# A graph kernel's second layer: two of three accumulating matmuls made one of 258 columns, for two of four row blocks

## The chip, the cores and the metric

The kernel runs on one core of one Trainium2 chip. The metric is the device time in microseconds of one execution. Every time below is of this one core; the profile is of one execution.

## The reference, cut to what matters

Two graph layers over N = 8192 nodes with 128 features and an 8192 x 8192 mask `adj`. The first is additive attention, the second a cosine attention; in each, masked weights are applied to all nodes' features.

```python
h = relu(layernorm(x));  x = x + elu(softmax(where(adj > 0, leaky(wh1 + wh2.T), NEG)) @ wh)     # layer 1
h = relu(layernorm(x))                                                                         # layer 2
Qn = cos_normalize(h @ Wq.T);  Kn = cos_normalize(h @ Wk.T)
att = softmax(where(adj > 0, Kn @ Qn.T, NEG), axis=1)
prop = att @ h
x = x + 0.5 * (mask * prop + (1 - mask) * h) + 0.5 * h          # mask: the row has a neighbour
```

The change touches `att @ h` of the second layer and the addition behind it.

## The kernel before

All engines' programs are written out by hand, one block for each engine, and kept together by counting semaphores. `x`, `h` and the results lie as 64 tiles of 128 nodes by 128 features.

**Precision by halves.** Large products run in fp16, each operand as a high and a low half: high by high, high by low, low by high, in this order (`parts`, three matmuls with one accumulator). In layer 1 (`chunk` in the tensor block, line 993) the values lie in `v2`, whose tile j takes 260 fp16 words: 129 of the high half (the features and a column of ones, which sums the weights), one unused, and the low half from word 130. In layer 2 the values lie in `u_buf`, 258 words (`UW`) to a tile: words 0 to 127 the high half, 128 and 129 ones, 130 to 257 the low half.

**Layer 2** goes over 16 chunks of 512 result rows (`i`), each of 4 row blocks of 128 (`it`), and in each chunk over 16 units of 4 value tiles (`n`, ring slot `k`). A unit passes through these steps:

- PE, `scores` (line 1059): 12 matmuls of 512 columns into banks 0 to 3, in two halves.
- ACT, `exps` (line 535): the exponential of each half, from the banks into the ring.
- DVE, `mask` (line 846): times the mask, which SP's queue has loaded.
- ACT, `high_part` (line 541): the fp16 high half of the weights.
- DVE, `low_part` (line 851): the low half.
- PE, `values` (line 1076), three units later (`LAG`): 4 value tiles x 4 row blocks x 3 matmuls = 48 matmuls of 129, 128 and 129 columns. The weights are the stationary operand, the values the moving one.

PE's order is scores of unit n, then values of unit n - 3. Scores wait for the exponential that frees the banks, values for the low half.

**The accumulators** of a chunk are two banks, 4 and 5 or 6 and 7 by the chunk's parity; each holds two row blocks of 129 columns (`acc1`), the second right behind the first. `start` is set on the first matmul in each bank alone.

**The chunk's epilogue** lies between units of the next chunk: `factors` on DVE (0.5 / sum from column 128 of each row block), `quotient` on ACT (line 550, reads the 128 columns of each row block times its factor into `e_t`), `kept` on DVE (line 878, four operations of 128x128), `total` on DVE (line 885, `e_y + e_t`), and the store on ACT's queue. For the last chunk it stands bare behind the last matmul.

Of the kernel before, what the change touches and what calls it, by code (L numbers as in the profile page):

```python
# [21 lines left out]
ALU = mybir.AluOpType  # L22
# [3 lines left out]
N, D, P = 8192, 128, 128  # L26
# [13 lines left out]
IT1 = IW // P  # L40
G1 = T // (STEP // IW) // RING
VW = D + 2
UW = 2 * D + 2
# [13 lines left out]

LN = ("diff", "total", "m2", "dsq", "between", "var", "rstd", "nbias")
EPI0 = ("den", "neg", "elu", "x1", "stats") + LN + ("hi", "lo")
EPI1 = ("some", "max", "recip", "scale", "keep", "kept", "y")  # L60


def graph_layers(nc, x, adj, w, wt, a, wqk, out):
    ctx = ExitStack()
    with ctx:
        def sb(name, shape, dt=F32):
            return ctx.enter_context(nc.sbuf_tensor(name, shape, dt))

        def sem(name):
            return ctx.enter_context(nc.semaphore(name))  # L70
# [22 lines left out]
        den = sb("den", [P, 4, IT0])  # L93
# [7 lines left out]
        u_buf = sb("u_buf", [P, T, UW], F16)  # L101
        hl_buf = sb("hl_buf", [P, 2, RING, STEP], F16)
# [26 lines left out]
        e_y = r_ring[:, 1, IW:2 * IW]  # L129

        bank = ctx.enter_context(nc.psum_tensor("bank", [P, 8, 512], F32))
# [58 lines left out]
        s_fv = sem("epilogue1_vector")  # L190
# [21 lines left out]
            return bank[:, 4 + i, :]  # L212

        def acc1(par, it):
            return bank[:, 4 + 2 * par + it // 2, (it % 2) * (D + 1):(it % 2 + 1) * (D + 1)]

        def slot(k, dt=F32):

# [132 lines left out]
        def _(act):  # L351
# [191 lines left out]
            def epilogue1(i, par):  # L543

                at = lambda step: len(EPI1) * i + EPI1.index(step) + 1

                def quotient():
                    act.wait_ge(s_fv, at("scale"))
                    for it in range(IT1):
                        ins = nc.scalar.activation(e_t[:, it * P:(it + 1) * P], acc1(par, it)[:, 0:D], ACT.Copy,  # L550
                                                   scale=den[:, 3, it:it + 1])
                    ins.then_inc(s_ofree, 1)

                def store():
                    act.wait_ge(s_fv, at("y"))
                    act.dma_start(out[:, bass.ds(i * IW, IW)], e_y).then_inc(s_out, 16)

                return quotient, store
# [36 lines left out]
        def _(dve):  # L595
            V = nc.vector
# [257 lines left out]
            def epilogue1(i, par):  # L854

                at = lambda step: len(EPI1) * i + EPI1.index(step) + 1
                s = bank[:, 4 + 2 * par:6 + 2 * par, 0:2 * (D + 1)].rearrange("p b (n c) -> p b n c", n=2)[:, :, :, D]
                c4 = lambda row: den[:, row, 0:IT1]
                c22 = lambda row: c4(row).rearrange("p (b n) -> p b n", b=2)

                def factors():
                    dve.wait_ge(s_pv, RING * G1 * (i + 1))
                    V.tensor_scalar(c22(1), s, 0.0, 0.5, ALU.is_gt, ALU.mult).then_inc(s_fv, 1)
                    V.tensor_scalar(c22(0), s, TINY, None, ALU.max).then_inc(s_fv, 1)
                    dve.wait_ge(s_fv, at("max"))
                    V.reciprocal(c4(2), c4(0)).then_inc(s_fv, 1)
                    dve.wait_ge(s_fv, at("recip"))
                    V.tensor_tensor(c4(3), c4(2), c4(1), ALU.mult).then_inc(s_fv, 1)  # L868
                    V.tensor_scalar(c4(0), c4(1), -1.0, 1.0, ALU.mult, ALU.add).then_inc(s_fv, 1)

                def kept():
                    dve.wait_ge(s_fv, at("keep"))
                    dve.wait_ge(s_fin, 32 * (i + 1))
                    if not (isinstance(i, int) and i == 0):
                        dve.wait_ge(s_out, 16 * i)
                    for it in range(IT1):
                        f = slice(it * P, (it + 1) * P)
                        ins = V.scalar_tensor_tensor(e_y[:, f], e_h[:, f], den[:, 0, it:it + 1], e_x1[:, f],
                                                     ALU.mult, ALU.add)
                    ins.then_inc(s_fv, 1)  # L880

                def total():
                    dve.wait_ge(s_fv, at("kept"))
                    dve.wait_ge(s_ofree, i + 1)
                    V.tensor_tensor(e_y, e_y, e_t, ALU.add).then_inc(s_fv, 1)

                return factors, kept, total

            def chunk1(i, par):
                first = isinstance(i, int) and i == 0  # L890
                parts = {}
                if not first:
                    factors, kept, total = epilogue1(i - 1, 1 - par)
                    parts = {(0, 3): factors, (1, 1): kept, (1, 3): total}

                for g in range(G1):
                    for k in range(RING):
                        turn = G1 * i + g
                        n = RING * turn + k
                        mask(n, k, turn)  # L900
                        if first and g == k == 0:
                            low(NI - 1)
                        else:
                            low_part(n - 1, (k - 1) % RING)
                        if isinstance(g, int) and (g, k) in parts:
                            parts[g, k]()
# [3 lines left out]
            for part in epilogue1(NI - 1, 1):  # L910
                part()
# [3 lines left out]
        def _(pe):  # L915
            mm = nc.tensor.matmul
# [33 lines left out]
            with pe.Fori(0, T // 8 - 2) as gg:  # L950
# [9 lines left out]
               start=True, stop=True).then_inc(s_vsum, 1)  # L960
# [7 lines left out]
            parts = ((0, 0), (0, 1), (1, 0))  # L968
# [94 lines left out]
            def values(i, q, k, par, head=False, tail=False):  # L1063

                n = RING * G1 * i + q


                pe.wait_ge(s_pl, n + 1)
                for m in range(4):
                    j = 4 * q + m  # L1070
                    for it in range(IT1):
                        f = slice(m * IW + it * P, m * IW + (it + 1) * P)
                        for ps, us in parts:
                            o = acc1(par, it)[:, 0:D + 1 - us]
                            v = u_buf[:, bass.ds(j, 1), us * (D + 2):us * (D + 2) + D + 1 - us]
                            ins = mm(o, hl_buf[:, ps, k, f], v.rearrange("p o c -> p (o c)"),  # L1076
                                     start=head and m == 0 and it % 2 == 0 and (ps, us) == (0, 0),
                                     stop=tail and m == 3 and (ps, us) == (1, 0), skip_group_check=True)
                ins.then_inc(s_pv, 1)

            def chunk1(i, par):

                first = isinstance(i, int) and i == 0
                for k in range(RING):
                    if first and k == 3:
                        pe.wait_ge(s_lo, 2 * NI)
                    if not (first and k == 0):
                        scores(i, 0, k, False)
                    if k >= LAG:
                        values(i, k - LAG, k - LAG, par, head=(k == LAG))  # L1090
                    elif not first:
                        values(i - 1, RING * G1 - LAG + k, RING - LAG + k, 1 - par, tail=(k == LAG - 1))
                with pe.Fori(0, G1 - 1) as h:
                    for k in range(RING):
                        scores(i, h + 1, k, False)
                        values(i, RING * h + k + RING - LAG, (k - LAG) % RING, par)
# [40 lines left out]
```

## Time and profile before

| | us |
|---|---|
| median of 3 runs (2218.17 to 2219.93) | 2218.35 |
| the profiled execution | 2218.35 |
| its span | 2216.6 |
| PE busy | 2164.0 (98%) |
| DVE busy | 1978.9 (89%) |
| ACT busy | 1641.7 (74%) |

An engine's busy time counts its records from start to end; PE's records overlap, as its matmuls are pipelined, so that the distance between two starts is what a matmul takes of the engine. PEld is the loading of weights, beside the matmuls. L12 means line 12. "Idle before" names how long an engine stood still and what released it.

### The profile page before, as it was taken

The numbers are of one execution on the slowest core, as the hardware profiler recorded it, in microseconds if no ns is written. First come the engines' busy times: TensorE is split into PE (matmuls) and PEld (weight loads), VectorE is DVE, ScalarE is ACT, GpSimd is POOL, SyncE is SP. The second block draws the span as 40 slices with busy tenths as digits, with TensorE's granted clock in tenths as the row PEclk, the third lists the DMA queues.
The fourth block names the chain that finished last, engine by engine and source line by source line (L and its number), as shares of the span: only waits on it lengthen the run. The fifth ranks groups of instructions, "written<-read, shape, count | busy, mean of one in ns | idle before, by whom it ended". The sixth has DMA issues, their size and how long they took to land.

```text
span 2216.6 us, 66895 instructions
## 1 busy us (share of the span) xinstructions
PE 2164.0 (98%) x28181; PEld 1781.4 (80%) x28181; DVE 1978.9 (89%) x1685; ACT 1641.7 (74%) x1446; POOL 1.4 (0%) x9
## 2 busy tenths in 40 slices
PE   5999999999999979999999999999999999999998
PEld 4999999999999966777777777777777777777776
DVE  7999999999999799888888888888888888888887
ACT  5777778878788667777777777777777777777776
POOL 0000000000000000000000000000000000000000
PEclk9999999999999999999999999999999999999999
DMA  6899999999999824565565665665665555656653
GB/s 251 308 367 396 392 401 398 400 404 396 397 404 388 351 76 162 191 217 195 208 219 191 215 212 195 218 206 202 210 200 214 205 202 211 211 203 205 219 194 114
DMA packets 153490, 573.37 MB, mean 259 GB/s; under 512 B 9888, under 2 KB 10336, under 8 KB 152928
## 3 DMA queue, kind: packets, MB, share of 16 engines
q1 hardware_dynamic: 144096, 549.78, 67.8%
q10 hardware_dynamic: 9216, 20.98, 2.4%
q8 instruction: 140, 2.29, 0.4%
q14 instruction: 38, 0.31, 0.0%
HBM read 558.11 MB, written 12.62 MB: 257 GB/s over the span
## 4 chain that ended last, share of the span: by engine, by line
PE 88%; DVE 7%; issue 4%; ACT 1%; DMA 0%; DVEq 0%; POOL 0%; ACTq 0%; POOLq 0%
PE bank L1076 31%; PE bank L1059 30%; PE bank L993 26%; DVE ring L788 4%; DVE hl_buf L813 1%; DVE hl_buf L714 0%; DVE norm L802 0%; DVE v_buf L820 0%; DVE q_buf L820 0%; PE bank L1020 0%; ACT hl_buf L419 0%; ACT ring L535 0%; DMA r_ring<-a_rows 0%; DVE stats L749 0%; DVE norm L810 0%
## 5 line engine op out<-in xcount | busy, mean ns | idle before, releaser
L535 ACT ACTIVATE ring<-bank 128x1024 f32<-128x1024 f32 x512 | 523.7, 1023 | 358.5 <-PE bank L1059 358.3
L1076 PEld LDWEIGHTS bank<-u_buf,hl_buf 128*128 128x128 f16 x12288 | 721.5, 97 | 60.1 <-DVE hl_buf L851 0.3
L846 DVE SCALAR_TENSOR_TENSOR ring<-ring 128x2048 f32<-128x2048 int32 x256 | 586.8, 2292 | 176.5 <-ACT ring L535 176.5
L1076 PE MATMUL bank<-u_buf,hl_buf 128*128 (+2 forms) x12288 | 742.3, 220 | 0.2 <-DVE hl_buf L851 0.2
L993 PE MATMUL bank<-v_buf,ring 128*128 128x129 f16 (+1 forms) x12288 | 713.1, 220 | 8.3 <-DVE ring L788 7.7
L993 PEld LDWEIGHTS bank<-v_buf,ring 128*128 128x128 f16 x12288 | 708.2, 98 | 13.3 <-issue 12.4
L1059 PE MATMUL bank<-v_buf,q_buf 128*128 128x512 f16 x3072 | 704.9, 379 | 2.3 <-ACT ring L535 1.3
L788 DVE SCALAR_TENSOR_TENSOR ring<-r_ring,th_word,ring 128x1024 f32<-128x1024 f32 x512 | 620.8, 1283 | 25.2 <-ACT ring L471 22.3
L851 DVE TENSOR_TENSOR hl_buf<-ring,hl_buf 128x2048 f16<-128x2048 f32 x256 | 584.8, 2285 | 0.0
L471 ACT ACTIVATE ring<-ring 128x2048 f32<-128x2048 int32 x256 | 481.1, 1907 | 94.1 <-DMA ring<-adj 90.5
L1059 PEld LDWEIGHTS bank<-v_buf,q_buf 128*128 (+1 forms) x3072 | 290.0, 98 | 305.4 <-issue 2.5
L541 ACT ACTIVATE hl_buf<-ring 128x2048 f16<-128x2048 f32 x256 | 487.1, 1903 | 0.6 <-DVE ring L846 0.6
L1020 PE MATMUL bank<-wqk_sb,hl_buf 128*128 128x256 f32 x128 | 33.2, 405 | 12.1 <-DVE hl_buf L813 11.7
L1020 PEld LDWEIGHTS bank<-wqk_sb,hl_buf 128*128 128x128 f32 x128 | 23.9, 197 | 18.3 <-ACT hl_buf L477 7.4
L445 ACT ACTIVATE hl_buf<-q_buf,nbias,rstd 128x128 f32<-128x128 f32 x64 | 25.8, 483 | 8.5 <-DVE nbias L617 8.5
L925 PE MATMUL bank<-ident,hl_buf 128*128 128x128 f32 x128 | 20.6, 289 | 9.7 <-DVE hl_buf L626 9.6
L401 ACT ACTIVATE v_buf<-hl_buf 128x516 f16<-128x516 f32 x16 | 10.2, 641 | 25.9 <-DVE hl_buf L714 25.9
L419 ACT ACTIVATE hl_buf<-bank,den 128x128 f32<-128x128 f32 x64 | 17.3, 381 | 12.7 <-DVE den L731 12.7
L925 PEld LDWEIGHTS bank<-ident,hl_buf 128*128 128x128 f32 x128 | 15.6, 148 | 13.5 <-DVE hl_buf L626 8.2
L550 ACT ACTIVATE r_ring<-bank,den 128x128 f32<-128x128 f32 x64 | 18.1, 371 | 6.7 <-DVE den L868 6.7
L1031 PE MATMUL bank<-ident,hl_buf 128*128 128x128 f32 x128 | 17.3, 278 | 4.1 <-DVE v_buf L820 4.0
L491 ACT ACTIVATE hl_buf<-bank 128x1024 f32<-128x1024 f32 x16 | 16.4, 1024 | 6.5 <-PE bank L1020 6.5
(102 smaller groups left out, 399.0 us busy)
## 6 DMA issues: line engine op xcount, KB each, us to landing
ring<-adj SPq DMA_DIRECT2D x512, 1024.0 KB, 5.4
r_ring<-a_rows SPq DMA_DIRECT2D x8, 512.0 KB, 7.3
x_dram<-q_buf ACTq DMA_DIRECT2D x8, 512.0 KB, 7.4
h_dram<-hl_buf ACTq DMA_DIRECT2D x8, 512.0 KB, 7.3
hl_buf<-h_dram SPq DMA_DIRECT2D x16, 256.0 KB, 2.7
r_ring<-x_dram ACTq DMA_DIRECT2D x16, 256.0 KB, 3.9
r_ring<-h_dram ACTq DMA_DIRECT2D x16, 256.0 KB, 4.1
out<-r_ring ACTq DMA_DIRECT2D x16, 256.0 KB, 3.9
```

Of the source, the lines that this page charges most:

```text
L445: ins = nc.scalar.activation(h_buf[:, it * P:(it + 1) * P], xs[:, bass.ds(c * C0 + it * P, P)], ACT.Relu, bias=nbias[:, it:it + 1], scale= ...
L471: nc.scalar.activation(slot(k), slot(k, I32), ACT.Sign).then_inc(s_sg, 1)
L535: nc.scalar.activation(p_ring[:, k, hf * 1024:(hf + 1) * 1024], bank[:, 2 * hf:2 * hf + 2, :].rearrange("p b n -> p (b n)"), ACT.Exp, scal ...
L541: nc.scalar.activation(hl_buf[:, 0, k, :], p_ring[:, k, :], ACT.Copy).then_inc(s_ph, 1)
L788: ins = V.scalar_tensor_tensor(half, r_ring[:, par, :].rearrange("p (b n) -> p b n", b=2), th_word[:, 2 * u + jj:2 * u + jj + 1], half, AL ...
L846: V.scalar_tensor_tensor(p_ring[:, k, :], adj_ring[:, k, :], 0.0, p_ring[:, k, :], ALU.is_gt, ALU.mult).then_inc(s_m, 1)
L851: V.tensor_tensor(hl_buf[:, 1, k, :], p_ring[:, k, :], hl_buf[:, 0, k, :], ALU.subtract).then_inc(s_pl, 1)
L925: ins = nc.tensor.transpose(dst[:, f], src[:, f], ident[:, :])
L993: ins = mm(acc0(par, it), weights0(k, ps)[:, it // 4, jj, f], v2[:, bass.ds((2 * j + us) * VW, D + 1)], start=False, stop=False, skip_grou ...
L1020: ins = mm(qk_banks(r)[:, k * 2 * D:(k + 1) * 2 * D], ht_ring[:, r, k * P:(k + 1) * P], wqk_sb[:, :], start=True, stop=True)
L1059: ins = mm(bank[:, 2 * hf + m, :], q_buf[:, qs, bass.ds(j * P, P)], k_buf[:, ks, bass.ds(i * IW, IW)], start=(x == 0), stop=(x == 2))
L1076: ins = mm(o, hl_buf[:, ps, k, f], v.rearrange("p o c -> p (o c)"), start=head and m == 0 and it % 2 == 0 and (ps, us) == (0, 0), stop=tai ...
```

## The change

In `values`, the row blocks 0 and 2 (the first of each bank) now take high weights by high and by low values in one matmul: the moving operand is the whole tile of `u_buf`, 258 columns, and the accumulator the first 258 columns of the bank (`acc1_wide`): the high product and the sums in columns 0 to 128, a second sum in 129, the high-by-low product in 130 to 257. Low weights by high values remain as a second matmul, on columns 0 to 128. The row blocks 1 and 3 keep their three matmuls, with an accumulator that begins at column 258 in place of 129. In `total`, DVE adds the 128 separate columns, times the factor, for both row blocks, and waits for that ("lows") ahead of the addition there was.

```diff
-EPI1 = ("some", "max", "recip", "scale", "keep", "kept", "y")
+EPI1 = ("some", "max", "recip", "scale", "keep", "kept", "lows", "y")
...
         def acc1(par, it):
-            return bank[:, 4 + 2 * par + it // 2, (it % 2) * (D + 1):(it % 2 + 1) * (D + 1)]
+            return bank[:, 4 + 2 * par + it // 2, (it % 2) * UW:(it % 2) * UW + D + 1]
+
+        def acc1_wide(par, it):
+            return bank[:, 4 + 2 * par + it // 2, 0:UW]
...
-                s = bank[:, 4 + 2 * par:6 + 2 * par, 0:2 * (D + 1)].rearrange("p b (n c) -> p b n c", n=2)[:, :, :, D]
+                s = bank[:, 4 + 2 * par:6 + 2 * par, D:D + UW + 1:UW]
...
                     dve.wait_ge(s_ofree, i + 1)
+                    for it in range(0, IT1, 2):
+                        f = slice(it * P, (it + 1) * P)
+                        ins = V.scalar_tensor_tensor(e_y[:, f], acc1_wide(par, it)[:, D + 2:UW], den[:, 3, it:it + 1],
+                                                     e_y[:, f], ALU.mult, ALU.add)
+                    ins.then_inc(s_fv, 1)
+                    dve.wait_ge(s_fv, at("lows"))
                     V.tensor_tensor(e_y, e_y, e_t, ALU.add).then_inc(s_fv, 1)
...
                         f = slice(m * IW + it * P, m * IW + (it + 1) * P)
-                        for ps, us in parts:
+                        if it % 2 == 0:
+                            v = u_buf[:, bass.ds(j, 1), :].rearrange("p o c -> p (o c)")
+                            mm(acc1_wide(par, it), hl_buf[:, 0, k, f], v, start=head and m == 0, stop=False,
+                               skip_group_check=True)
+                        for ps, us in parts[2:] if it % 2 == 0 else parts:
                             o = acc1(par, it)[:, 0:D + 1 - us]
                             v = u_buf[:, bass.ds(j, 1), us * (D + 2):us * (D + 2) + D + 1 - us]
-                            ins = mm(o, hl_buf[:, ps, k, f], v.rearrange("p o c -> p (o c)"),
-                                     start=head and m == 0 and it % 2 == 0 and (ps, us) == (0, 0),
+                            ins = mm(o, hl_buf[:, ps, k, f], v.rearrange("p o c -> p (o c)"), start=False,
                                      stop=tail and m == 3 and (ps, us) == (1, 0), skip_group_check=True)
```

On PE, the first value tile of a unit of values, before; ISA rows set an address register, and a row of two matmuls holds the last of one row block and the first of the next:

```order
L1076 ISA
L1076 MATMUL bank<-u_buf,hl_buf 128x129
L1076 ISA
L1076 MATMUL bank<-u_buf,hl_buf 128x128
L1076 MATMUL bank<-u_buf,hl_buf 128x129 x2
L1076 MATMUL bank<-u_buf,hl_buf 128x128
L1076 MATMUL bank<-u_buf,hl_buf 128x129 x2
L1076 MATMUL bank<-u_buf,hl_buf 128x128
L1076 MATMUL bank<-u_buf,hl_buf 128x129 x2
L1076 MATMUL bank<-u_buf,hl_buf 128x128
L1076 MATMUL bank<-u_buf,hl_buf 128x129
```

The same place now, in the changed kernel's line numbers:

```order
L1084 ISA
L1084 MATMUL bank<-u_buf,hl_buf 128x258
L1089 MATMUL bank<-u_buf,hl_buf 128x129 x2
L1089 ISA
L1089 MATMUL bank<-u_buf,hl_buf 128x128
L1089 MATMUL bank<-u_buf,hl_buf 128x129
L1084 MATMUL bank<-u_buf,hl_buf 128x258
L1089 MATMUL bank<-u_buf,hl_buf 128x129 x2
L1089 MATMUL bank<-u_buf,hl_buf 128x128
L1089 MATMUL bank<-u_buf,hl_buf 128x129
```

Twelve matmuls of a value tile became ten; 1544 columns became 1546.

On DVE, the end of a chunk's epilogue within the next chunk, now (mask, low half, the two new operations, the total, and the next unit's mask and low half):

```order
L849 SCALAR_TENSOR_TENSOR ring<-ring 128x2048 [waits adj_in3,exp_ready]
L854 TENSOR_TENSOR hl_buf<-ring,hl_buf 128x2048 [waits high_ready]
L890 SCALAR_TENSOR_TENSOR r_ring<-bank,den,r_ring 128x128 [waits layer1_sums_read,epilogue1_vector]
L890 SCALAR_TENSOR_TENSOR r_ring<-bank,den,r_ring 128x128
L894 TENSOR_TENSOR r_ring<-r_ring 128x512 [waits epilogue1_vector]
L849 SCALAR_TENSOR_TENSOR ring<-ring 128x2048 [waits adj_in0,exp_ready]
L854 TENSOR_TENSOR hl_buf<-ring,hl_buf 128x2048 [waits high_ready]
```

The two rows of line 890 are new, and the total waits for them; nothing else moved on DVE.

## Rows read from the trace of the kernel before

**Rows 1.** The page: span, PE's busy time, its granted clock in 40 slices
```profile
span 2216.6 us, 66895 instructions
...
PE 2164.0 (98%) x28181; PEld 1781.4 (80%) x28181; DVE 1978.9 (89%) x1685; ACT 1641.7 (74%) x1446; POOL 1.4 (0%) x9
...
PEclk9999999999999999999999999999999999999999
```

**Rows 2.** The page: the chain that ended last, by engine and by line
```profile
PE 88%; DVE 7%; issue 4%; ACT 1%; DMA 0%; DVEq 0%; POOL 0%; ACTq 0%; POOLq 0%
PE bank L1076 31%; PE bank L1059 30%; PE bank L993 26%; DVE ring L788 4%; DVE hl_buf L813 1%; DVE hl_buf L714 0%; DVE norm L802 0%; DVE v_buf L820 0%; DVE q_buf L820 0%; PE bank L1020 0%; ACT hl_buf L419 0%; ACT ring L535 0%; DMA r_ring<-a_rows 0%; DVE stats L749 0%; DVE norm L810 0%
```

**Rows 3.** The waits, whole program: total us, times, longest
```profile
ACT ring L535 <- PE bank L1059: 358.3, 506, 1.2
DVE ring L846 <- ACT ring L535: 176.5, 237, 1.0
...
PE bank L1059 <- ACT ring L535: 1.3, 1, 1.3
...
PE bank L1076 <- DVE hl_buf L851: 0.2, 1, 0.2
```

**Rows 4.** The timeline of PE, 1488 to 1494 us: start, duration, what
```profile
1488.54 2.75 PE L1059 MATMUL bank<-v_buf,q_buf 128*128 128x512 f16 x12
1491.13 2.90 PE L1076 MATMUL bank<-u_buf,hl_buf 128*128 x48
1493.87 2.75 PE L1059 MATMUL bank<-v_buf,q_buf 128*128 128x512 f16 x12
```

**Rows 5.** The page: groups of instructions, busy us and mean ns, idle before
```profile
L1076 PE MATMUL bank<-u_buf,hl_buf 128*128 (+2 forms) x12288 | 742.3, 220 | 0.2 <-DVE hl_buf L851 0.2
...
L1059 PE MATMUL bank<-v_buf,q_buf 128*128 128x512 f16 x3072 | 704.9, 379 | 2.3 <-ACT ring L535 1.3
```

**Rows 6.** The chain in order of time, first layer: start, us, what
```profile
208.97 330.78 PE bank L993 x5760
```

**Rows 7.** The timeline of PE, looks of 0.01 us: first start at each value tile
```profile
1405.89 0.39 PE L1076 MATMUL bank<-u_buf,hl_buf 128*128 x4
...
1407.95 0.39 PE L1076 MATMUL bank<-u_buf,hl_buf 128*128 x4
...
1408.63 0.59 PE L1059 MATMUL bank<-v_buf,q_buf 128*128 128x512 f16 x2
```

**Rows 8.** The timeline of DVE around a chunk's epilogue, 1470 to 1488 us
```profile
1470.15 1.14 DVE L878 SCALAR_TENSOR_TENSOR r_ring<-r_ring,den 128x128 f32<-128x128 f32 x4
...
1480.81 0.69 DVE L885 TENSOR_TENSOR r_ring<-r_ring 128x512 f32<-128x512 f32 x1
1481.73 2.29 DVE L846 SCALAR_TENSOR_TENSOR ring<-ring 128x2048 f32<-128x2048 int32 x1 [0.23 <-ACT ring L535]
...
1487.06 2.29 DVE L846 SCALAR_TENSOR_TENSOR ring<-ring 128x2048 f32<-128x2048 int32 x1 [0.83 <-ACT ring L535]
```

**Rows 9.** The timeline of ACT beside it
```profile
1467.41 1.13 ACT L550 ACTIVATE r_ring<-bank,den 128x128 f32<-128x128 f32 x4
...
1486.92 1.90 ACT L541 ACTIVATE hl_buf<-ring 128x2048 f16<-128x2048 f32 x1
1490.03 1.02 ACT L535 ACTIVATE ring<-bank 128x1024 f32<-128x1024 f32 x1 [1.21 <-PE bank L1059]
```

**Rows 10.** The chain in order of time, its end: start, us, what
```profile
2211.87 1.15 DVE r_ring L878 x4
2213.02 0.36 issue
2213.39 0.69 DVE r_ring L885
```

**Rows 11.** The timeline, the drain after the last scores
```profile
2205.43 5.65 PE L1076 MATMUL bank<-u_buf,hl_buf 128*128 128x129 f16 x96 [0.17 <-DVE hl_buf L851]
```

## The prediction

> **What bounds the kernel now.** I read the page first. The profiled span is 2216.6 us, PE is busy for 98% of it, and its granted clock stands at the top tenth in every slice [rows 1]; this is the upper level, 2.4 GHz. The chain that ended last is 88% PE, and 31% of the span is line 1076, the values matmuls that the change edits [rows 2]. A busy PE can still be a waiting PE, so I looked at the waits: in the whole program PE waited 0.2 us for the low halves of line 851 and 1.3 us for the exponentials of line 535, while ACT stood 358.3 us and DVE 176.5 us behind others [rows 3]. In the second layer both stand behind PE, and nothing stands ahead of it. So what PE saves there is saved in the end, until DVE or ACT runs out of slack.
>
> The pace comes from the timeline in the middle of that layer. One unit is 12 score matmuls, 2.59 us from first start to first start (1488.54 to 1491.13), and 48 values matmuls, 2.74 us (1491.13 to 1493.87) [rows 4]. The busy time per matmul, 220 and 379 ns [rows 5], is the length of a pipelined record and no cost; the step between starts is. It is 215.8 ns for 512 columns. 512 / 2.4 is 213.3, so **a matmul costs its columns at 2.4 GHz plus 2.5 ns**. By the same sum the values triple (129 + 128 + 129 = 386 columns) should take 160.8 + 7.5 = 168.3 ns, but 2.74 us / 16 triples is 171.3. There are 3.0 ns in each triple that neither columns nor the fixed cost explain.
>
> Where do they sit? The first layer has the same triple at line 993 and takes more: 5760 matmuls in 330.78 us [rows 6], 57.4 ns each against 57.1 here (2.74 / 48) and 56.1 by the sum. The extra is 1.3 ns there and 1.0 ns here, about three quarters of it. The layouts differ in just this. In layer one the low half of row j begins at byte 520j + 260 (buffers begin on multiples of 32 bytes), never on a multiple of 16. In layer two it begins at 516j + 260, which is a multiple of 16 for one j in four, the last of each unit. The narrow looks agree as far as hundredths allow: three groups of 12 starts take 2.06 us (1405.89 to 1407.95), 0.687 each, the fourth 0.68 [rows 7]. So I put the extra, about 4 ns (3 x 1.3), on the matmul by the low half whenever its row begins off a multiple of 16. The high half begins off such a multiple too, in every second row in layer one (520j) and in three of four in layer two (516j); if its two matmuls paid 4 ns each there, a triple of layer one would carry 8 ns and not 4. So it seems not to pay.
>
> **The change part by part.**
>
> PE, even row blocks. Per unit 8 times (4 value tiles, 2 row blocks) a triple becomes a pair: 258 columns, then 129. The wide one is not in the trace. By columns plus 2.5 ns it is 107.5 + 2.5 = 110.0; the other 53.75 + 2.5 = 56.25; together 166.3 ns against 171.3. The saving is 5.0 ns, of which 2.1 is one fixed cost less one added column (column 129, the second one), and 2.9 is the extra that goes because the wide row begins where the high one does. There are 16 chunks x 16 units x 8 = 2048 pairs: **-10.2 us**.
>
> The bounds of the wide matmul: a straight line through 57.1 ns at 128.7 columns and 215.8 at 512 [rows 4] gives 110.7, and with 57.1 for the second 167.8: 3.5 ns a pair, -7.2 us. With no fixed cost at all it would be 107.5: -15.4 us. If it keeps the 3.0 ns, see the second case below. I take 110.0, as the fixed cost is measured on the longest matmul and the wide one is long.
>
> If the pace of short matmuls were set by their weight loads, the number of matmuls and not their columns would count: three would become two at 57.1 ns each and the wide one would cost little more than a short one. The 215.8 ns of 512 columns, which are the columns' own time, speak against this [rows 4]. The Trainium skill, page "TensorE: Matmul & The Clock Gate", section "Back-to-back issue gap", has such a rule: loads and matmuls together sustain about 81 ns per matmul at 128 columns and 131 at 512. By it a triple of 243 ns would become a pair of some 180 (an estimate from the page's two figures), a gain of over 100 us; this trace disagrees at both ends, with 57.1 and 215.8 ns, so it gets no more than 0.01, within the last case below.
>
> PE, odd row blocks: the same triple, its accumulator moved from column 129 to 258 of its bank. Nothing added or removed; 0, and no gain or loss is shown, since both row blocks sit inside the same 2.74 us.
>
> Weight loads: 2048 fewer. None is waited for now (the only wait before line 1076 in the layer is for DVE), so they are worth 0 by themselves.
>
> DVE, in the stream. After each chunk two SCALAR_TENSOR_TENSOR of 128x128 read the low sums from the bank, and a wait stands between them and the total. Four of that form at line 878 take 1.14 us [rows 8], so two take about 0.6, with the wait 0.7 us; ACT's reads of a bank of this size (four in 1.13 us, line 550) [rows 9] price a PSUM operand no dearer. They stand ahead of the next mask (line 846), which now waits 0.23 us behind the total and would start some 0.5 us late. It has 0.83 us of idle in the next unit to come back [rows 8]. Who waits for that mask? ACT's high copy, which starts at 1486.92 while the mask ends at 1484.02 [rows 8, 9]: 2.9 us of room. Cost 0. Were that cover gone, ACT has 1.21 us of idle ahead of its next exponential, whose end at 1491.05 PE only needs at 1493.87 [rows 4, 9]: PE loses only from a delay of about 6.9 us. Over a chunk DVE needs 16 x 4.57 us and some 3.3 for the epilogue, 76.4 us, and PE's chunk becomes 16 x 5.29 = 84.6. DVE does not become the bound.
>
> DVE, at the end. After the last matmul the epilogue is bare: line 878 runs 1.15 us, then 0.36 of issue, then the total, 0.69 us [rows 10]. The two additions and their wait stand in that line: **+0.7 us**. Bounds: 0.6, if the present 0.36 us gap hides the wait, and 1.1, if the new step has such a gap of its own.
>
> The drain: the last two units of values start when the low half is done (PE was idle 0.17 us at 2205.43) [rows 11], so one unit's 0.04 us is not saved. That is below the rounding.
>
> Sum: -10.2 + 0.7 = -9.5 us. The profiled execution took 2218.35 us, 1.75 beyond its span, and is the median of the runs shown itself. Forecast **2208.9 us**. The new unit is 2.70 + 2.59 = 5.29 us.
>
> **The rivals.** A change of 0.2%, 4.4 us, is about what a measurement can tell from none: the bounds are 2213.9 and 2222.8.
>
> The extra stays. If the 3.0 ns have to do with turning from high weights to low ones, or if the wide row pays for its unaligned second half, a pair costs 166.3 + 3.0 = 169.3, the saving is 2.0 to 2.1 ns, -4.2 + 0.7 = -3.5: 2214.9 us, no change by the bound. For it: the trace shows the extra per triple only, and that it is the alignment of the low half rests on 0.3 ns between two layers. Against it: that ratio is the three quarters which the addresses ask for. The page "SBUF — State Buffer" of the Trainium skill, section "Specifications (TRN2)", says that SBUF is read in lines of 16 bytes and that each crossing to a new line has a price. Read simply, that would let the wide row pay like the low one, and would give the 2214.9.
>
> The odd row blocks gain as well. If the extra is a matter of pace, three short matmuls in a row each with its load, the wide one could give PE's queue time to run ahead and the following triple would fall to 168.3 too: another 2048 x 3.0 = 6.1 us, 2202.8. Against it: in the last quarter of each unit the pace is the same and the extra seems gone.
>
> The wide matmul is slower than its columns. Slower by 0.2% needs 4.4 - 0.7 = 3.7 us over 2048 pairs, 1.8 ns: a pair of 173.1, a wide matmul of 116.8. It decides from there on. The mechanism would be that a read which begins off a multiple of 16 pays 4 ns for each 128 columns once it is longer than one half, and in every row: 8 ns, a wide matmul of 118.0, a pair of 174.3 and an end at 2218.35 + 6.1 + 0.7 = 2225.2 us. For it: no matmul in this trace reads 258 columns at such a start. Against it: the high half begins at the same places and pays nothing visible.
>
> DVE as the bound instead, or a gain that is hidden anyway, needs the 6.9 us above. I give it, with everything else, what is left.
>
> **How the numbers follow.** The forecast with the alignment story has 0.60; the extra stays 0.20; the odd blocks gain too 0.09; the wide one is slow 0.06; something hides the gain 0.05. The range reaches up to the second case, 2215.5, with a little for its own tail step, and down to 2204.0, which holds a wide matmul 2.4 ns cheaper than I take it but leaves the third case out. Faster by over 0.2% is the first and third case and a little of the second, where the saving is near the bound: 0.72. Slower 0.06. The same 0.22.
>
> **What would show it.** In the profile after: 26133 matmuls (28181 - 2048); from first values start to first score start 2.70 us in place of 2.74 (2.72 if the extra stays, 2.67 if the odd blocks gain), and the scores' 2.59 unchanged. In a narrow look the wide matmul's successor starts 0.11 us after it. DVE's idle ahead of the mask after the total goes from 0.23 to 0, and ACT's idle of 1.21 stays. The stretch from the last matmul's end to the last DVE operation grows by 0.7 us. The forecast is wrong if the step from the wide matmul to the next is not 110 ns within 2, if PE shows idle time ahead of lines of the second layer, or if the granted clock falls.

## The result and the profile after

The changed kernel takes 2208.76 us, median of 6 runs (2208.27 to 2209.08), against 2218.45 for the kernel before on the same chip: a ratio of 0.9955, 95% interval 0.9945 to 0.9965. The forecast was 2208.9. The profiled execution has a span of 2207.1 us, 9.5 less than before.

The page of the kernel after: its head, PE's busy time, the granted clock, and the chain by line (1084 is the wide matmul, 1089 the others of the values, 1068 the scores).

```profile
span 2207.1 us, 62831 instructions
...
PE 2156.9 (98%) x26133; PEld 1748.4 (79%) x26133; DVE 1986.9 (90%) x1717; ACT 1642.4 (74%) x1446; POOL 1.4 (0%) x9
...
PEclk9999999999999999999999999999999999999999
...
PE bank L1068 30%; PE bank L1002 27%; PE bank L1089 21%; PE bank L1084 10%; DVE ring L791 4%; DVE hl_buf L816 1%; DVE hl_buf L717 0%; DVE norm L805 0%; DVE v_buf L823 0%; DVE q_buf L823 0%; PE bank L1029 0%; ACT hl_buf L422 0%; ACT ring L538 0%; DMA r_ring<-a_rows 0%; DVE stats L752 0%
```

2048 matmuls are gone, as said, and the clock stands where it stood [rows 1]. PE's busy time fell by 7 us only, though the span fell by 9.5; records that overlap are no measure of what a matmul costs. The measure from here on is the stretch from the first start of a values matmul to the last, which the view of one source line gives. Before (line 1076), then after (lines 1084 and 1089); the columns behind the count are the shortest, median and longest record in ns, then first and last start in us:

```profile
L1076 PE MATMUL bank<-u_buf,hl_buf x12288: 217/220/230, 857.2 to 2210.9; 128*128 x148, 128*128 128x129 f16 x34, 128*128 128x128 f16 x17
```

```profile
L1084 PE MATMUL bank<-u_buf,hl_buf x2048: 272/272/284, 857.3 to 2200.8; 128*128 x140, 128*128 128x258 f16 x47
L1089 PE MATMUL bank<-u_buf,hl_buf x8192: 217/220/223, 857.4 to 2201.1; 128*128 x150, 128*128 128x129 f16 x38, 128*128 128x128 f16 x12
```

**The values stretch** was 2210.9 - 857.2 = 1353.7 us and is 2201.1 - 857.3 = 1343.8: 9.9 us less. Everything ahead of it takes the same time. What stands behind it is the bare epilogue, in the chain in order of time:

```profile
2201.07 0.24 PE bank L1089 x4
2201.31 0.02 issue
...
2202.09 1.15 DVE r_ring L881 x4
2203.24 0.03 issue
2203.26 0.62 DVE r_ring L890 x2
2203.88 0.02 issue
2203.90 0.69 DVE r_ring L894
```

The two additions take 0.62 us and 0.02 of waiting, but the 0.36 us of issue that stood behind line 878 [rows 10] is 0.03 now. From the last matmul's end to DVE's end it was 2214.08 - 2211.08 = 3.00 us [rows 10, 11] and is 2204.59 - 2201.31 = 3.28: 0.3 us more. -9.9 + 0.3 leaves -9.6 of the 9.5 found.

The stream around an epilogue, on DVE and then on ACT:

```profile
1476.37 0.60 DVE L890 SCALAR_TENSOR_TENSOR r_ring<-bank,den,r_ring 128x128 f32<-128x128 f32 x2
1477.01 0.69 DVE L894 TENSOR_TENSOR r_ring<-r_ring 128x512 f32<-128x512 f32 x1
1477.62 2.28 DVE L849 SCALAR_TENSOR_TENSOR ring<-ring 128x2048 f32<-128x2048 int32 x1
...
1482.54 2.29 DVE L849 SCALAR_TENSOR_TENSOR ring<-ring 128x2048 f32<-128x2048 int32 x1 [0.43 <-ACT ring L538]
```

```profile
1485.47 1.02 ACT L538 ACTIVATE ring<-bank 128x1024 f32<-128x1024 f32 x1 [1.17 <-PE bank L1068]
```

DVE's idle ahead of the mask behind the total is gone (0.23 in [rows 8]), the next mask waits 0.43 (0.83 before), and ACT keeps its idle, 1.17 for 1.21 [rows 9]. The cover held.

**Where in a unit the time went** needs the steps between starts. The following is worked out from the starts in the traces, over the 252 units of values that stand between scores: the mean time in ns of each of the four value tiles and of the unit, and the median steps within the second tile and within the fourth (each step is the time from that matmul's start to the next start). The kernels below the line are the experiments.

```
               tile 1    2    3    4   unit    steps in tile 2                        steps in tile 4
before            687  686  687  678   2737    56 60 56 56 59 56 56 60 56 56 59 56    56 56 56 56 56 57 57 56 57 57 56 58
after             677  675  676  670   2698    109 56 57 60 56 109 56 57 60 56        109 56 57 56 57 110 57 57 56 57
---
e1_low_on         678  680  680  680   2719    61 55 56 56 56 58 57 56 57 57 56 57    61 55 56 56 56 58 57 56 57 57 56 57
e2_low_off        678  681  681  683   2723    61 55 56 56 56 58 56 56 58 56 55 58    59 55 58 56 55 59 56 55 59 56 55 59
e3_split          687  686  686  682   2742    56 60 56 56 59 56 56 60 56 56 59 56    56 60 56 56 56 57 57 61 56 56 56 57
f1_order2         678  678  680  678   2715    58 55 55 58 56 56 57 57 57 57 57 57    56 56 57 56 58 57 57 57 57 57 57 57
f3_wide_order2    672  672  673  672   2688    58 55 109 56 57 57 110 57 57 57        56 56 110 57 57 57 110 57 57 57
g1_gap            678  680  678  681   2718    59 55 56 56 59 56 56 59 56 56 55 57    59 55 56 56 59 56 56 59 56 56 55 57
g2_even130        685  684  685  675   2730    56 59 56 56 59 56 56 60 56 56 59 56    56 55 57 57 56 57 57 56 57 57 56 57
g3_one_wide       681  680  681  673   2714    109 56 57 60 56 56 59 56 56 59 56      109 56 57 56 57 57 56 57 57 56 57
```

The unit is 2698 ns, as forecast (2.70 us). The wide matmul steps 109 to 110 ns, as forecast too, and wide and short together take 165 to 167 ns, where 166.3 was forecast. The triples of the odd row blocks did not stay as they were: in tiles 1 to 3 one takes 172.5 ns now and took 171.2, in tile 4 169.2 and took 169.9. The 60 of the kernel before stands on the second matmul of each triple (high by low) in tiles 1 to 3 and not in tile 4, again as forecast. The reason given for it is another matter.

### The profile page after: what moved, and what is told of

Same layout as the page of the kernel before. It is cut to its first block, busy times and chain, and to the rows that moved or that the text cites. A ratio compares the mean times of both kernels' runs of the same rounds, so it can differ in the third digit from the quotient of the medians.

```text
span 2207.1 us, 62831 instructions
## 1 busy us (share of the span) xinstructions
PE 2156.9 (98%) x26133; PEld 1748.4 (79%) x26133; DVE 1986.9 (90%) x1717; ACT 1642.4 (74%) x1446; POOL 1.4 (0%) x9
## 4 chain that ended last, share of the span: by engine, by line
PE 88%; DVE 7%; issue 4%; ACT 1%; DMA 0%; DVEq 0%; POOL 0%; ACTq 0%; POOLq 0%
PE bank L1068 30%; PE bank L1002 27%; PE bank L1089 21%; PE bank L1084 10%; DVE ring L791 4%; DVE hl_buf L816 1%; DVE hl_buf L717 0%; DVE norm L805 0%; DVE v_buf L823 0%; DVE q_buf L823 0%; PE bank L1029 0%; ACT hl_buf L422 0%; ACT ring L538 0%; DMA r_ring<-a_rows 0%; DVE stats L752 0%
## 5 line engine op out<-in xcount | busy, mean ns | idle before, releaser
L1089 PE MATMUL bank<-u_buf,hl_buf 128*128 (+1 forms) x8192 | 704.3, 220 | 0.0
L1089 PEld LDWEIGHTS bank<-u_buf,hl_buf 128*128 128x128 f16 x8192 | 631.9, 98 | 55.8
L1084 PE MATMUL bank<-u_buf,hl_buf 128*128 (+1 forms) x2048 | 557.9, 272 | 0.2 <-DVE hl_buf L854 0.2
L1084 PEld LDWEIGHTS bank<-u_buf,hl_buf 128*128 128x128 f16 x2048 | 197.0, 96 | 30.3 <-DVE hl_buf L854 0.4
```

Of the source, the lines that this page charges most:

```text
L1084: mm(acc1_wide(par, it), hl_buf[:, 0, k, f], v, start=head and m == 0, stop=False, skip_group_check=True)
```

## The experiments

**Is it the alignment of the low half?** e1 and e2 keep the kernel before and put the low halves into a plane of their own. In e1 each begins on a multiple of 16 bytes, in e2 none does.

```diff
-        u_buf = sb("u_buf", [P, T, UW], F16)
+        u_all = sb("u_buf", [P, T * UW + 16], F16)
+        u_hi = u_all[:, 0:T * (D + 2)].rearrange("p (t c) -> p t c", c=D + 2)
+        u_lo = u_all[:, T * (D + 2):T * UW].rearrange("p (t c) -> p t c", c=D)      # e2: both bounds + 2
...
-                            v = u_buf[:, bass.ds(j, 1), us * (D + 2):us * (D + 2) + D + 1 - us]
+                            v = (u_hi, u_lo)[us][:, bass.ds(j, 1), 0:D + 1 - us]
```

> The kernel before, all triples kept; the values of layer 2 lie in two planes, so that the low half of every tile begins on a multiple of 16 bytes (the high half in one tile of four). Theory (the extra of about 4 ns sits on the matmul by a low half that begins off such a multiple): every triple falls to about 168.7 ns, a unit of 48 matmuls from 2.74 to 2.70 us, the time by 12 x 4 ns x 256 = 10 to 12 us, ratio about 0.995. Rival (the extra comes with the turn from high to low weights, or with the pace of short matmuls): unit 2.74 us, ratio 1.000.

> As e1_low_on, but the low plane begins 4 bytes later, so that no low half begins on a multiple of 16 bytes; nothing else differs. Theory: the last value tile of each unit pays too, unit 2.75 us, 4 x 4 ns x 256 = +4 us against before, +15 us against e1. Rival (turn or pace): the same as e1 and before, unit 2.74 us.

e1: 2214.07 us, ratio 0.9979 (0.997 to 0.9988). e2: 2214.38 us, 0.9981 (0.9972 to 0.999). Their values stretches, e1 and then e2, are 1349.0 and 1349.5 us:

```profile
L1078 PE MATMUL bank<-u_buf,hl_buf x12288: 217/220/231, 858.0 to 2207.0; 128*128 x148, 128*128 128x129 f16 x34, 128*128 128x128 f16 x17
```

```profile
L1078 PE MATMUL bank<-u_buf,hl_buf x12288: 217/219/231, 858.6 to 2208.1; 128*128 x148, 128*128 128x129 f16 x34, 128*128 128x128 f16 x17
```

**The theory of the prediction falls.** With no low half on a multiple of 16, e2 should have been 4 us slower than before and 15 slower than e1; it is as fast as e1, and both gain 4 to 5 us, where 10 to 12 were expected of e1. The rival of a turn or a pace falls as well, as it forecast no change. The alignment itself is worth at most 2723 - 2719 = 4 ns in a unit of 16 low halves, and in tile 1, whose four low halves are unaligned in e2 and aligned in e1, it is worth nothing (678 and 678).

The steps suggest what is left. In e1 the 60s are gone but a 61 stands on the first matmul of tiles 2 to 4 and not of tile 1. There the high rows lie 260 bytes apart: the row of tile j begins where the row of tile j - 1, read just before, has ended, in the same 16 bytes of SBUF, except where 260j is a multiple of 16, which is tile 1. In the kernel before, the low half begins in the 16 bytes in which the high half ended (257 and 260, 773 and 776, 1289 and 1292), except in tile 4 (1805 and 1808). A block of 8 bytes would not do: 773 and 776 lie in different ones, and tile 2 has its 60s. Nor would one of 32: 1805 and 1808 share one, and tile 4 has none. (That the buffers begin on a multiple of 16 bytes no view shows; the tiles that pay are those that it asks for.) In layer 1 the halves meet so in every tile, and there the median steps of every triple are 56, 60, 56. This is the second theory: **a matmul pays when its moving operand begins in the 16-byte line in which the operand read just before it ended**, below called a seam. By it e1 loses 12 seams of a unit and gets 3 others. The wide matmul reads across that place within one instruction and pays nothing.

**Is the gain the merge?** e3 keeps the new accumulators and the additions on DVE and cuts the wide matmul in two.

```diff
-                            mm(acc1_wide(par, it), hl_buf[:, 0, k, f], v, start=head and m == 0, stop=False,
-                               skip_group_check=True)
+                            for c in range(2):
+                                h = slice(c * (D + 1), (c + 1) * (D + 1))
+                                mm(acc1_wide(par, it)[:, h], hl_buf[:, 0, k, f],
+                                   u_buf[:, bass.ds(j, 1), h].rearrange("p o c -> p (o c)"),
+                                   start=head and m == 0 and c == 0, stop=False, skip_group_check=True)
```

> The changed kernel with its accumulators and its DVE additions, but the wide matmul cut into two of 129 columns again (the second begins at column 129, 516j + 258 bytes, never a multiple of 16). If the gain comes from the merge, it goes: triples of the even row blocks 3 x 56.25 + 4 = 172.8 ns, unit 2.75 us, time about 2218.4 + 3.7 + 0.7 = 2222.8 us, ratio about 1.002. Rival (the gain comes from where the odd accumulators now begin, column 258 for 129): stays near 0.9955.

2220.29 us, ratio 1.0009 (1.0 to 1.0018), values stretch 2212.6 - 857.8 = 1354.8 us. The gain is gone, so the merge makes it, not the place of the odd accumulators. The 2222.8 expected are not reached: the unit, 2742 ns, grew by 5 and not by 14. The steps show the seam again: cut at byte 258, the second matmul begins in the line of the first's end in tile 4 too (1805 and 1806), and there the 60s now stand in tile 4 as well, on the even row blocks alone.

**Does each pair save its part?** g3 has the wide matmul for row block 0 alone, and one addition behind it on DVE in place of two.

```diff
-                    for it in range(0, IT1, 2):
+                    for it in range(1):
...
-                        if it % 2 == 0:
+                        if it == 0:
...
-                        for ps, us in parts[2:] if it % 2 == 0 else parts:
+                        for ps, us in parts[2:] if it == 0 else parts:
```

> The changed kernel with the wide matmul for row block 0 alone; block 2 has its three matmuls. Half the pairs: 1024 x 4.9 ns = 5.0 us less than before plus 0.2 at the end, 2213.5 us, ratio 0.9978, unit 2.718 us. If the gain comes from DVE or the end and not from each pair: not half.

2213.38 us, ratio 0.9974 (0.9965 to 0.9983), values stretch 2205.9 - 858.1 = 1347.8, 5.9 less than before. The time says half, with its interval; the unit (2714) says 23 of 39 ns, a little more than half. The gain is made pair by pair.

**Is DVE's cover as deep as read?** e4 is the changed kernel with 12 more operations behind the two new ones, in 15 of 16 chunks. Their results are not used.

```diff
-EPI1 = ("some", "max", "recip", "scale", "keep", "kept", "lows", "y")
+EPI1 = ("some", "max", "recip", "scale", "keep", "kept", "lows", "p0", "p1", "p2", "y")
...
-                    ins.then_inc(s_fv, 1)
+                    last = i == NI - 1
+                    ins.then_inc(s_fv, 4 if last else 1)
                     dve.wait_ge(s_fv, at("lows"))
+                    for step in () if last else ("p0", "p1", "p2"):
+                        for it in range(IT1):
+                            f = slice(it * P, (it + 1) * P)
+                            ins = V.scalar_tensor_tensor(e_h[:, f], acc1_wide(par, 0)[:, D + 2:UW], den[:, 3, 0:1],
+                                                         e_x1[:, f], ALU.mult, ALU.add)
+                        ins.then_inc(s_fv, 1)
+                        dve.wait_ge(s_fv, at(step))
```

> The changed kernel with 12 more DVE operations of 128x128 behind the two new ones, in each chunk but the last: about 3.6 us more of DVE work in one piece, ahead of a mask, results unused. Theory (PE loses only from a delay of about 6.9 us): the time of the changed kernel, 2208.8 us, ratio 0.9955; the mask late by about 4 us and ACT's idle gone for some units, PE's 0. Rival (what DVE adds in the stream is paid at the end): 15 x 3.6 = 54 us more, ratio about 1.02; or, with only the 2.9 us of ACT's room covered, 15 x 1.2 = 18 us, ratio 1.004.

2208.67 us, ratio 0.996 (0.9947 to 0.9974), the time of the changed kernel. The timeline of DVE and the waits from 900 to 2190 us in e4:

```profile
1476.56 3.45 DVE L898 SCALAR_TENSOR_TENSOR r_ring<-bank,den,r_ring 128x128 f32<-128x128 f32 x12
```

```profile
ACT ring L538 <- PE bank L1076: 314.9, 459, 1.2
DVE ring L849 <- ACT ring L538: 105.7, 154, 0.8
ACT hl_buf L544 <- DVE ring L849: 13.8, 15, 0.9
```

15 x 3.45 = 52 us of work went in, and ACT does wait for the mask now, once in each chunk, 0.9 us, but the exponentials' room takes that up and PE never appears as a waiter. DVE's 90% in the page is no bound of this layer.

**The second theory, by order.** f1 is the kernel before; only the order within a value tile of layer 2 changes, the four products by low values first, so that no low half follows its high half. f3 does it on top of the change, with the two such products that are left, those of row blocks 1 and 3. The diff is f1's.

```diff
-                    for it in range(IT1):
+                    for its, ips in ((range(IT1), parts[1:2]), (range(IT1), (parts[0], parts[2]))):
+                      for it in its:
                         f = slice(m * IW + it * P, m * IW + (it + 1) * P)
-                        for ps, us in parts:
+                        for ps, us in ips:
...
-                                     start=head and m == 0 and it % 2 == 0 and (ps, us) == (0, 0),
+                                     start=head and m == 0 and it % 2 == 0 and (ps, us) == (0, 1),
```

> The kernel before, with only the order of layer 2's matmuls changed: in each value tile the four products with low values come first, then high by high and low by high of each row block. Layout, sizes and counts stay. Second theory (a matmul pays 4 to 5 ns when its moving operand begins in the 16-byte line of SBUF in which the operand read just before it ended; in layer 2 that is the low half behind the high half in three tiles of four, in layer 1 always): no such seam is left, unit 2.69 to 2.71 us against 2.74, 7 to 11 us less, ratio 0.995 to 0.997. First theory (alignment of the low half alone), which e1 and e2 speak against: 2.74 us, ratio 1.000. Rival (the extra belongs to the matmul with low weights that follows high ones): 2.74 us too.

> The changed kernel, its odd row blocks' products with low values moved to the front of each value tile. Second theory: the 6 seams left in each unit of 40 matmuls go, unit 2.698 to 2.67 us, 6 us less than the changed kernel, 2202.5 us, ratio 0.9928. Rivals: 2208.8 us, ratio 0.9955.

f1: 2213.14 us, ratio 0.9975 (0.9966 to 0.9985), values stretch 2205.0 - 856.9 = 1348.1, 5.6 less than before:

```profile
L1077 PE MATMUL bank<-u_buf,hl_buf x12288: 217/220/231, 856.9 to 2205.0; 128*128 x148, 128*128 128x129 f16 x33, 128*128 128x128 f16 x18
```

The 60s on the high-by-low matmuls are gone from every tile with layout, sizes and counts untouched, and with the low halves as unaligned as before. That is what the second theory says and neither of the others. The size falls short: 2715 for 2695 to 2710 ns, 5 us for 7 to 11. A seam costs the step of 60, but the steps behind it are then 56 where they are 57 without it, so 12 seams of a unit are worth 22 ns, **1.8 ns each** and not 4 to 5. (By tile 4 against the others in the kernel before it is 2.0 each.) Steps of 58 and 59 at the front of some tiles remain, with no seam at them; the unit is 8 ns above the 2707 that 16 triples without any extra would take, at 56.7 and 55.8 ns for 129 and 128 columns.

f3: 2206.12 us, ratio 0.9946 (0.9932 to 0.9959), 2.6 us below the changed kernel where 6 was expected. The two intervals overlap, so the steps have to carry this one: six seams, 11 ns a unit, the same 1.8 ns each, and 256 x 11 ns is 2.8 us.

**By layout.** g1 keeps the order and puts 16 bytes between the halves, with the low half never on a multiple of 16. Four small buffers moved into the scratch space to make room.

```diff
-        u_buf = sb("u_buf", [P, T, UW], F16)
+        u_wide = sb("u_buf", [P, T, 268], F16)
+        u_hi, u_lo = u_wide[:, :, 0:D + 2], u_wide[:, :, 138:138 + D]
...
-                            v = u_buf[:, bass.ds(j, 1), us * (D + 2):us * (D + 2) + D + 1 - us]
+                            v = (u_hi, u_lo)[us][:, bass.ds(j, 1), 0:D + 1 - us]
```

> The kernel before, its order kept; a tile of the values takes 268 words and the low half begins at byte 276, 16 bytes of room behind the high half, so that it never begins on a multiple of 16 bytes and never in the line in which the high half ends (four small buffers moved to make room). Second theory (the seam): no step of 60 ns between the starts is left, unit 2.71 to 2.72 us, 4 to 7 us less than before, ratio 0.9975. First theory (alignment): the extra in all four tiles, 2.75 us, ratio 1.002.

2213.18 us, ratio 0.9976 (0.9966 to 0.9986), unit 2718 ns: the time and the unit that the second theory expected, and all four tiles without the extra that alignment asked for. One part missed. Each of tiles 2 and 4 keeps three steps of 59, on its first matmul and on two of its four by low values, where no seam is. These tiles take 680.4 ns, the others 678.3. So not every long step is a seam, and what these are is open.

**Odd columns.** g2 gives the matmuls by high values 130 columns, so that the second accumulator of a bank begins at column 130 in place of 129.

```diff
-                            o = acc1(par, it)[:, 0:D + 1 - us]
+                            o = acc1(par, it)[:, 0:D + 2 - 2 * us]
...
```

> The kernel before with 130 columns in place of 129 in layer 2's matmuls by high values (the second column of ones; its sums are not used). If a matmul costs its columns at 2.4 GHz plus 2.5 ns, 32 columns more in a unit: 2.74 to 2.75 us, +3.4 us, ratio 1.0015. If columns are taken two at a time and 129 cost what 130 cost (129: 56.7 ns and not 56.25): unit and time unchanged, ratio 1.000.

2217.42 us, ratio 0.9993 (0.9984 to 1.0002): no change, and a unit of 2730 ns against 2737 with 32 columns more. The 130th column is free, and 129 columns step 56.7 ns where no extra is (f1's second half of a tile), which is 130 / 2.4 + 2.5 and not the 56.25 of the sum. Why the unit even falls by 7 ns isn't settled.

**The same order in layer 1.** f2 does in line 993 what f1 does in layer 2; f4 is f3 and f2 together.

```diff
-                            for it in range(IT0):
+                            for it, (ps, us) in ([(it, parts[1]) for it in range(IT0)]
+                                                 + [(it, p) for it in range(IT0) for p in (parts[0], parts[2])]):
                                 f = slice((it % 4) * P, (it % 4 + 1) * P)
-                                for ps, us in parts:
+                                if True:
```

> The kernel before, with the same new order in layer 1 alone (line 993). Second theory: 4096 seams go, a unit of 48 matmuls falls from 2.75 to 2.69 or 2.70 us, 13 to 16 us less if PE is the bound throughout; DVE has 2 x 1.28 us and its epilogue in each unit and may take back up to half: 6 to 15 us less, ratio 0.993 to 0.997. Rivals: no change.

> f3 with f2's order in layer 1. Second theory: the two add up, 2187 to 2197 us, ratio 0.986 to 0.990. Rivals: 0.9955.

f2: 2215.3 us, ratio 0.9987 (0.9978 to 0.9996), 3 us less, half of the least expected. The median unit of 48 fell from 2753 to 2721 ns (from the starts): 2.0 ns for each of its 16 seams, and over 256 units 8 us. Layer 1 did not pass it on. Before, its first and last matmul start 715.0 us apart (line 993); in f2 (line 994) 712.8 (its profiled execution, 2217.5 us, is the longest of its runs):

```profile
L993 PE MATMUL bank<-v_buf,ring x12288: 217/219/316, 57.7 to 772.7; 128*128 128x129 f16 x100, 128*128 x99
```

```profile
L994 PE MATMUL bank<-v_buf,ring x12288: 217/220/316, 57.8 to 770.6; 128*128 128x129 f16 x100, 128*128 x99
```

The windows from 300 to 660 us say why: before, then f2 (busy us of PE, PE's loads, DVE, ACT, POOL), and a wait that f2 has in that stretch and the kernel before has not:

```profile
300.00:660.00 360.00, 359.78 (x6260) 359.12 (x6258) 344.03 (x359) 287.78 (x224) 0.00 (x0) 1.00 1.02 400
```

```profile
300.00:660.00 360.00, 356.81 (x6280) 355.87 (x6278) 345.51 (x359) 286.91 (x224) 0.00 (x0) 1.00 1.02 400
...
PE bank L994 <- DVE ring L788: 3.2, 6, 0.7
```

DVE is busy for 96% of that stretch in both, and in f2 PE waits for it; PE got through 6280 matmuls for 6260. f4 took 2202.65 us, ratio 0.9931 (0.9918 to 0.9945), above the 2187 to 2197 expected, since both parts are smaller. It is the fastest version here, 6.1 us below the changed kernel by the medians.

## Why the prediction came out

- **The bound**: PE, and it pays the end directly. Right: 9.9 us off the values stretch, 9.5 off the span.
- **The wide matmul**, 110.0 ns by its columns plus a fixed cost taken from the longest matmul: right, 109 to 110.
- **The saving of a pair**, 5.0 ns: measured (2737 - 2698) / 8 = 4.9. The pair was priced well, but of the two parts of the saving each was sized wrongly. In tile 4, where no seam is before or after, two merges save 8 ns, 3.9 each; from f1 to f3, both without these seams, eight merges save 28 ns, 3.5 each. So a merge by itself is worth **3.5 to 3.9 and not 2.1**. Of that, 2.5 follows from columns plus 2.5 ns with 129 counted as 130 (56.7 + 55.8 + 56.7 = 169.2 against 110.0 + 56.7); the rest is open. In tiles 1 to 3 a merge saves 5.2 (10.3 / 2, before rounding). The extra that goes is then worth 1.0 to 1.4 a pair on the mean, **not 2.9**. The sum came out because both parts had to add up to the same measured 171.3.
- **The cause of the extra** is the step that failed. "I put the extra on the matmul by the low half whenever its row begins off a multiple of 16" was argued from two layers in which alignment and seam always go together; e1 and e2 part them. The number under it does not hold either. Layer 1 does not have the same triple: line 993 reads `D + 1` columns by low values too, 387 and not 386. With 129 columns at 56.7 ns and 128 at 55.8, that is 0.9 ns of a triple, the whole 0.3 ns a matmul between the layers, from which the prediction read that the extra here is three quarters of the one there. That the seams do stand in three tiles of four is shown by the steps, not by that ratio. The page "SBUF — State Buffer" of the Trainium skill, section "Specifications (TRN2)", puts a price on each crossing to a new 16-byte line. In the runs a half that touches one line more (e2 against e1) costs at most 4 ns in a unit, 0.3 ns each, and it is a line entered twice by two matmuls that costs 1.8. That the wide one pays neither, and so that the extra goes with the merge, was right for another reason than the one given. In this the forecast was lucky: the chance of 0.60 stood on the alignment.
- **The extra stays** (2214.9): did not happen. Nor did the odd row blocks gain as that rival had it: they keep their 60s in tiles 1 to 3 and take 1.3 ns more there, 0.7 less in tile 4. By row blocks, a pair takes 5.6 ns less than its triple did and an odd triple 0.8 more on the mean, so the 0 given for them was off too; the 4.9 above is both together. Nor was the wide one slow.
- **DVE in the stream**, 0: right, and e4 shows it for 52 us of added work. **DVE at the end**, +0.7: measured +0.3, below the stated bound of 0.6. The two operations cost the 0.62 expected, but the 0.36 us of issue ahead of the total went. It stands in front of the total in all kernels with the old epilogue (before, e1, e2, f1, f2, g1, g2), and in front of nothing in those with the new one. Before, both things that the total waits for had ended by the profile when it began at 2213.39, line 550 on ACT at 2212.93 and line 878 at 2213.02. What the 0.36 us are stays open.

## What to carry to other kernels

In this kernel, whose values stretch is dense matmuls of some 130 columns, each matmul saved was worth 3.5 to 3.9 ns though its columns stayed; two products with the same stationary operand and neighbouring moving operands can be one. A small regular extra in the steps between starts should be pinned to its position in the pattern, and the candidates (alignment, neighbourhood, order) parted by a run each before one is believed: here a sum was right to 0.2 us with its reason wrong. And two stretches that are called the same should be compared operand by operand: one column more was taken for a difference of 0.3 ns in alignment. Before speeding up the busiest engine, look whether the next one has room in that stage: the order that gave layer 2 its 5 us gave layer 1 only 3 of 8.

## What the runs showed of the hardware

- Two matmuls in a row whose moving operands share a 16-byte line of SBUF (the first ends in it, the second begins in it) cost 1.8 ns more than without in layer 2 (f1, f3) and 2.0 in layer 1 (f2), though the step itself is 4 ns longer; the next steps make up for the rest.
- 129 columns cost what 130 cost (g2: the unit is not longer), 56.7 ns between starts at the upper clock level; 128 cost 55.8, 258 cost 109 to 110, 512 cost 215.8.
- The order of the same matmuls on the same operands changed a unit by 22 ns of 2737 (f1) and by 32 of 2753 (f2).
